# A hybrid layer on one core: order of steps in the first batch and last batches, and small TensorE products by 32 columns

## The edit

- The output products (scores by values, queries by state) and the state products (keys by values) had 128 columns of stationary operand each; now each is four products of 32 columns into four quarters of the partitions, with the same 64 moving columns. The last level's product of 64 columns becomes two of 32.
- In the attention of batches 0 to 7 the first two mixes of the next batch are blended in another order: (1, 0), (2, 0), then both x5 of the second half, then (1, 1), (2, 1); ahead of the first batch the order stays.
- In the first batch a level takes 0.3 of a share of the folding where it took 1.0, a turn of keys 0.3 for 0.5, so that 37 of the 49 folding steps of `woven` stand ahead of the levels for 25; and the low-rank products with their mixes for values, queries and gate come after the first and second of the four k products in place of after the third and fourth group.
- In the attention of batch 0 the products "xl" and the first mix of batch 1 come sooner, between the transposes "zt B" and the projections.

```diff
-    o += halves(1) + [("roundq", 1, "all"), ("S", 0, "b"), ("xl", 1)] + x5["A"] + [("turn", 0)] + blend((1, 0))
-    o += x5["B"] + blend((1, 1), (2, 0), (2, 1))
+    o += halves(1) + [("roundq", 1, "all"), ("S", 0, "b"), ("xl", 1)] + x5["A"] + [("turn", 0)] + (blend((1, 0)) if b < 0 else blends["A"])
+    o += x5["B"] + blend((1, 1), (2, 0), (2, 1)) if b < 0 else mixed["B"]
...
-    share = [{"k": 1.0, "v": 1.0, "ga": 1.0, "w": 1.0, "g": 1.0, "r": 1.0, "A": 1.0, "kt": 0.5}.get(s[1], 0.0)
+    share = [{"k": 1.0, "v": 1.0, "ga": 1.0, "w": 1.0, "g": 1.0, "r": 1.0, "A": 0.3, "kt": 0.3}.get(s[1], 0.0)
...
+def behind(o, step, new):
+    at = o.index(step) + 1
+    return o[:at] + new + o[at:]
...
 def folded_into(main):
...
+    def moved(o, anchor, steps):
+        return behind([s for s in o if s not in steps], anchor, steps)
+
+    low_rank = [[(0, kind, n, c) for n in (3, 0, 4) for kind in kinds]
+                for c in range(NC) for kinds in (("x5",), ("blend", "mix"))]
+    main = moved(main, (0, "k", 0, 1), low_rank[0] + low_rank[1])
+    main = moved(main, (0, "k", 1, 1), low_rank[2] + low_rank[3])
...
+def first_half(main, attention):
+
+    if B == 1:
+        return main + attention
+    early = [(1, "xl", 0), (1, "xl", 1)] + [(1, "x5", 1, c) for c in range(NC)]
+    early += [(1, kind, 1, c) for c in range(NC) for kind in ("blend", "mix")]
+    o = behind(main + [s for s in attention if s not in early], (0, "zt", "B", 0), early[0:1])
+    o = behind(o, (0, "proj", 0, 1, 0), early[1:2])
+    return behind(o, (0, "zt", "B", 1), early[2:])
...
-                                ins = mm(ps[a:a + s, at + s:at + 2 * s], kg[:, h, at:at + s],
-                                         q[:, h, at + s:at + 2 * s], start=True, stop=True)
+                                for r in range(0, s, SUB):
+                                    ins = mm(ps[a + r:a + r + SUB, at + s:at + 2 * s], kg[:, h, at + r:at + r + SUB],
+                                             q[:, h, at + s:at + 2 * s], start=True, stop=True)
...
-                    ins = mm(ps[:, h * DV:(h + 1) * DV], kt[:, h, c, :], v[:, c, h * DV:(h + 1) * DV],
-                             start=True, stop=True)
+                    for a in range(0, P, SUB):
+                        ins = mm(ps[a:a + SUB, h * DV:(h + 1) * DV], kt[:, h, c, a:a + SUB], v[:, c, h * DV:(h + 1) * DV],
+                                 start=True, stop=True)
...
-                        dst = ps[:, (c % 2) * D + h * DV:(c % 2) * D + (h + 1) * DV]
-                        ins = mm(dst, scores[:, h, c, :], v[:, c, h * DV:(h + 1) * DV], start=True, stop=(c == 0))
+                        at = (c % 2) * D + h * DV
+                        for a in range(0, P, SUB):
+                            ins = mm(ps[a:a + SUB, at:at + DV], scores[:, h, c, a:a + SUB], v[:, c, h * DV:(h + 1) * DV],
+                                     start=True, stop=(c == 0))
                         if c >= 1:
-                            ins = mm(dst, qf[:, h, c * P:(c + 1) * P], state[:, c - 1, h, :], start=False,
-                                     stop=True)
+                            for a in range(0, P, SUB):
+                                ins = mm(ps[a:a + SUB, at:at + DV], qf[:, h, c * P + a:c * P + a + SUB],
+                                         state[:, c - 1, h, :], start=False, stop=True)
```

More of the change, by code:

```diff
@@ L175, in woven @@
     return o
+def behind(o, step, new):
+    at = o.index(step) + 1
+    return o[:at] + new + o[at:]
 def folded_into(main):
-    def behind(o, step, new):
-        at = o.index(step) + 1
-        return o[:at] + new + o[at:]
+    def moved(o, anchor, steps):
[4 more added lines that the diff above has]
+    main = moved(main, (0, "k", 1, 1), low_rank[2] + low_rank[3])
     start, end = main.index((0, "wa")) + 1, main.index((0, "s", 0))
@@ L199, in whole_program @@
     until = first.index((0, "zt", "F", 0))
-    o = folded_into(ahead + first[0:until]) + first[until:] + attention_steps(0, 1 if B > 1 else None)
+    o = folded_into(ahead + first[0:until]) + first_half(first[until:], attention_steps(0, 1 if B > 1 else None))
     for b in range(1, B):
@@ L245 @@
 PART = {"low": slice(0, HT), "high": slice(HT, T), "all": slice(0, T)}
-BLENDS = [step[2:] for step in PROGRAM if step[0:2] == (0, "blend")]
+BLENDS = [[step[2:] for step in PROGRAM if step[0:2] == (b, "blend")] for b in range(B)]
 def hybrid_kernel(nc, io, out):
@@ L501, in copied @@
                 "xl": lambda i: (xl_ready, i + 1),
-                "x5": lambda n, c: (mixd_ready, BLENDS.index((n, c)) + 1),
+                "x5": lambda n, c: (mixd_ready, BLENDS[b].index((n, c)) + 1),
                 "wa": lambda: (wa_ready, 1),
@@ L692, in mixed @@
             def mixed(n, c):
-                pool.wait_ge(*after(mixd_ready, BLENDS.index((n, c)) + 1))
+                pool.wait_ge(*after(mixd_ready, BLENDS[b].index((n, c)) + 1))
                 dst = mix[:, MIX_SLOT[n], c, :]
@@ L1475, in mixed @@
             def mixed(n):
-                pe.wait_ge(*after(mix_ready, max(BLENDS.index((n, c)) for c in range(NC)) + 1))
+                pe.wait_ge(*after(mix_ready, max(BLENDS[b].index((n, c)) for c in range(NC)) + 1))
                 return mix[:, MIX_SLOT[n]]
```

## What the kernel has to compute

```python
shifted = jnp.pad(x, ((0, 0), (1, 0), (0, 0)))[:, :-1]
delta = shifted - x
xl = jnp.tanh((x + delta * xp_mu) @ xp_W1.T)
x5 = jnp.einsum('blnr,hnr->blnh', xl.reshape(B, T, 5, -1), xp_W2.reshape(D, 5, -1)) + x_bias
mur, muw, muk, muv, mug = (x5[:, :, i] for i in range(5))
r = (x + delta * mur) @ r_W.T
w = -exp(tanh((x + delta * muw) @ w_A.T) @ w_B.T + w_b)
k = (x + delta * muk) @ k_W.T
v = (x + delta * muv) @ v_W.T
g = tanh((x + delta * mug) @ g_A.T) @ g_B.T + g_b
# per head (4 heads, keys 128 wide, values 64 wide), over the tokens:
#   o_i = q_i (h + u * k_i v_i);  h = h * exp(w_i) + k_i v_i
o = layernorm(o) * gn_w + gn_b
y = (o * silu(g)) @ o_W.T
```

## The kernel as it stood

| | before |
|---|---|
| time, median of three | 1842.77 us |
| profiled execution, its own time | 1836.73 us |
| its span | 1834.9 us |
| TensorE matmul busy | 1724.4 us (94%) |
| TensorE weight load busy | 1230.1 us (67%) |
| VectorE, ScalarE, GpSimd busy | 969.0, 718.9, 669.9 us |
| TensorE's share of the chain that ended last | 73% |
| mean granted TensorE clock | 0.961 |

### Its profile

The page is one execution under the profiler, slowest core; times in us unless marked ns, Lnnn a source line. Parts: engine busy times, 40 slices in busy tenths (PEclk is TensorE's granted clock), DMA queues, the critical chain, the costliest instruction groups (busy, mean ns, idle before and its releaser), DMA issues.

```text
span 1834.9 us, 38186 instructions
## 1 busy us (share of the span) xinstructions
PE 1724.4 (94%) x16020; PEld 1230.1 (67%) x16020; DVE 969.0 (53%) x1982; ACT 718.9 (39%) x1438; POOL 669.9 (37%) x844
## 2 busy tenths in 40 slices
PE   5678999999999999999999999999999999999988
PEld 2467458865588546884579745886468845797457
DVE  3763656355662656536574455635565365733531
ACT  2523462334523355224633346233552345323431
POOL 4633336233432326323263333423353332722110
PEclk9679999999999999999999999999999999999799
DMA  4210000000000000000000000000000000000000
GB/s 161 60 47 12 1 13 3 1 23 13 2 2 1 24 13 3 1 16 8 12 3 1 24 13 2 2 1 24 13 3 1 12 12 1 3 1 12 1 1 12
DMA packets 20377, 25.56 MB, mean 14 GB/s; under 512 B 976, under 2 KB 18928, under 8 KB 20208
## 3 DMA queue, kind: packets, MB, share of 16 engines
q1 hardware_dynamic: 19872, 22.07, 3.6%
q0 software_dynamic: 336, 1.05, 0.2%
HBM read 18.92 MB, written 4.19 MB: 13 GB/s over the span
## 4 chain that ended last, share of the span: by engine, by line
PE 73%; DVE 8%; POOL 6%; ACT 5%; issue 3%; POOLq 0%; DVEq 0%; ACTq 0%
PE ring L1459 17%; PE ring L1444 16%; PE ring L1420 6%; PE ring L1600 5%; PE ring L1430 5%; PE attn_out L1620 4%; PE ring L1558 3%; PE ring L1580 3%; POOL big L724 2%; PE ring L1583 2%; POOL decay_blocks L711 2%; PE ring L1603 2%; PE ring L1534 2%; PE ring L1412 1%; PE ring L1498 1%
## 5 line engine op out<-in xcount | busy, mean ns | idle before, releaser
L1224 DVE TENSOR_REDUCE maxes<-ring 128x2 f32<-128x1024 f32 (+6 forms) x295 | 198.1, 728 | 102.3 <-PE ring L1583 101.4
L672 POOL TENSOR_TENSOR rstd<-mean_var,eps_and_power 128x2 f32<-128x2 f32 x96 | 19.3, 201 | 491.6 <-DVE mean_var L1066 491.6
L1459 PE MATMUL ring<-w_down,big 128*128 128x256 f32 x768 | 172.3, 379 | 0.0
L724 POOL TENSOR_TENSOR big<-big,decay_blocks 128x256 f32<-128x256 f32 x192 | 142.1, 769 | 53.5 <-issue 46.7
L1459 PEld LDWEIGHTS ring<-w_down,big 128*128 128x128 f32 x768 | 144.3, 190 | 18.7
L1157 DVE TENSOR_TENSOR big<-big,decay_blocks 128x256 f32<-128x256 f32 x192 | 143.7, 774 | 1.0
L1600 PE MATMUL ring<-big 32*128 32x512 f32 (+3 forms) x1024 | 130.2, 495 | 4.7 <-issue 2.5
L695 POOL TENSOR_TENSOR mix<-mix,z_t 128x512 f32<-128x512 f32 x80 | 85.2, 1094 | 129.1 <-DVE mix L1113 129.1
L1444 PE MATMUL ring<-maxes,w_mlp 128*128 128x256 f32 x512 | 124.8, 400 | 0.0
L929 ACT ACTIVATE big<-ring,up_bias 128x256 f32<-128x256 f32 x192 | 80.5, 470 | 97.9 <-PE ring L1444 97.9
L1444 PE MATMUL ring<-maxes,w_up 128*128 128x256 f32 x512 | 115.9, 380 | 0.7 <-ACT maxes L871 0.7
(11 more groups left out here) (189 smaller groups left out, 3391.2 us busy)
## 6 DMA issues: line engine op xcount, KB each, us to landing
x_in<-in_x SPq DMA_DIRECT2D x8, 512.0 KB, 3.5
out<-x_z_xb SPq DMA_DIRECT2D x8, 512.0 KB, 3.0
delta<-in_x SPq DMA_DIRECT2D x7, 512.0 KB, 3.5
w_mlp<-in_wm SPq DMA_DIRECT2D x2, 1024.0 KB, 6.3
w_mlp<-in_w_exp_t SPq DMA_DIRECT2D x1, 1028.0 KB, 10.9
v_ones<-in_w_con SPq DMA_DIRECT2D x1, 1024.0 KB, 11.3
w_mlp<-in_low_up SPq DMA_DIRECT2D x1, 1016.0 KB, 7.6
w_attention<-in_low_down SPq DMA_DIRECT2D x1, 1016.0 KB, 8.5
```

The source lines that it names most:

```text
L724: nc.gpsimd.tensor_tensor(kv, kv, dv.unsqueeze(2).to_broadcast([P, T // (2 * s), s]), ALU.mult).then_inc(*one(kg_level))
L1224: nc.vector.tensor_reduce(maxes[:, t % 2, qt, 32 * gs[0] + row:32 * gs[-1] + row + 1:32], banks[:, first:last, lo:hi], AX_X, ALU.max).then ...
L1459: ins = mm(ps[:, a * D:(a + 1) * D], gelu(tag, m)[:, tok:tok + P], wd[:, m, :], start=(m == 0), stop=(m == NF - 1))
```

## Forecast, written ahead of the run

TensorE was taken to set the pace from the second batch on. Savings of 26 us (products), 3 (levels), 2 (earlier mixes) and 2 ("xl") made 33 us less: 1810 us, between 1796 and 1826 us.

## Measured

The kernel now needs 2.8% less time.

The kernel takes 1790.46 us (1784.90 to 1792.01, four runs) for 1842.37 us before on the same chips: a ratio of 0.9715, 95% interval 0.9699 to 0.9731, so some 52.5 us less. In what follows batch 0 is the first batch and batch 1 the second. The new blend order stands in the attention of every batch that has a next one, 0 to 6, and not in the last batches alone.

What follows compares the result with a forecast made beforehand.

Steps and rivals of the forecast that it cites:

- The new blend order is worth nothing either way: Blending the next batch's first two mixes in another order, in the attention, was given no gain and no loss.
- The products: Output and state products by 32 columns, 16 ns each: 3.7 us less per batch, some 26 us with the last level.
- The last level: Its 16 instructions in 1.15 us become twice as many over only two quarters; 0.1 us counted.
- The strongest way to the other side: Quarters do not overlap with 64 moving columns, 35 ns per instruction: outputs and states cost 11.2 us per batch, kernel 1854 us.
- The first batch: Fewer folding steps in the levels, earlier mixes and sooner "xl" products: 7 us less in all.
- The levels: First batch: twelve folding steps of some 0.43 us leave, 5 us; ScalarE and VectorE take them earlier, 3 us left.
- The earlier value product: First batch: the earlier mixes take some 2 us of the 4.19 us ahead of the value product.
- The "xl" products of batch 1: They fill idle time such as the 2.92 us ahead of the projection; rotations behind wait in part: 2 us less.

## Review

### Why the prediction was wrong

**The main cause of the outcome.** Two parts carry most of the gain. The first is the output and state products by 32 columns: with them alone the kernel took 1813.86 us for 1841.28, 27.4 us less by the ratio, of 52.5. In batches 1 to 7 (batch 0 is the first) the outputs take 3.3 to 5.1 us for 6.2 and the states 1.6 for 2.6. The second is the blend order. A blend is VectorE's reading of a low-rank product for the next batch out of its PSUM bank. The order brings 14.5 us alone and 19.5 us on top of the rest, most of it through TensorE's clock: 34 instructions right behind the first blends take 7.79 us at a granted clock of 0.56 before and 4.67 us at 1.00 after. The changes to the first batch bring 9.6 us. 27.4 + 14.5 + 9.6 are 51.5 us, so the parts add up within their intervals. In the timed runs the granted clock over the whole span was 0.955 to 0.963 before and 0.971 to 0.976 after. One minus the granted clock, times the span, is some 78 us before and 49 us after: by this estimate the clock can be up to 29 of the 52 us.

**The step that failed: "The new blend order is worth nothing either way".** In the old order the blend (2, 0) was VectorE's third, in the new one it is the second, so it frees its PSUM bank one blend (0.68 us) sooner. TensorE waits for that bank in the middle of the first attention score products of every batch. The wait in the rows is 0.19 us, the stretch 0.66 us longer, and I took it for all that the order could change. I had not looked at what the clock did next: the four decay products (the first product of the next batch's decay, right behind the scores) took 3.73 us in batch 1 and 1.94 us in batch 0, a difference that stood in the trace before. The forecast had no term for the clock. With the order alone changed the kernel took 1826.11 us for 1841.28, and the clock fell in two of batches 1 to 6 for six. With the whole change and VectorE's first blend done twice, so that the bank came as late as before, the wait (0.23 us) and the drop (five of six batches) came back and the kernel took 1809.68 us. Over all eight profiled kernels the clock fell in 27 of 30 of these batches where TensorE waited for the bank and in 4 of 18 where it did not; in batch 0 it held once and fell once with that wait, and fell once in six without it. So the late bank brings the drop on in most batches. It is neither the only way to it, nor does it do so every time, and what decides the single case stays open.

The Trainium skill describes such a case under "TensorE: Matmul & The Clock Gate", in the section "A second HAM failure mode: psum-queue depth-cycling": as PSUM banks are cycled, very short idle times of TensorE between groups of matmuls make the clock swing between its two levels. The traces agree for the most part: TensorE was busy without a break from 394.0 to the wait of 0.19 us, and the clock was at half 2 us behind that wait; but 4 of the drops came without it.

**The products: the mechanism right, the sum right in part by luck.** I put an instruction of 32 columns with 64 moving columns at 16 ns, between the 10.7 ns measured with 32 moving columns and its double. It took 15 to 17 ns where nothing stopped it (3.26 us for 224, 1.62 for 96). But TensorE then stops for up to 2 us at a time where the profile shows nothing that it waits for: with the products alone these stops come to 9.0 us in batches 1 to 7, and to none before. So these batches saved some 17 us, 2.5 us each, for the 3.2 that I had counted after letting 85% of 3.8 through for fear of VectorE's states and norms. The 27.4 us measured for 26 forecast come out by what the forecast did not have. In the first batch, the outputs, right behind the levels, ran at a low clock with wide products in two of three traces (11.8 us) and take 4.7 to 5.9 us with narrow ones; and in the timed runs the granted clock was 0.960 to 0.967 with the products alone for 0.955 to 0.963 before. The last level was worth nothing, for 0.1 us.

**The strongest way to the other side**, quarters that do not overlap at 35 ns each, did not come about: 17 ns is half of that. Even with its stops the slowest batch has 5.05 us for 224, 23 ns.

**The first batch: near in sum, not in its terms.** The levels got 3.0 us shorter, as forecast (46.3 to 43.3 us from the r products to the turn of the keys), as VectorE had less folding to do there. The earlier value product, counted at 2 us, brought none: it starts at 42.18 us for 45.69, then the gate product waits 4.26 us for ScalarE, which has more of the folding ahead of the levels now, and the r products start at 55.79 us for 55.52. The "xl" products of batch 1 filled idle time as forecast: from the first transpose of the attention to the decay products it is 27.7 us for 29.9. In the profiled execution the clock then fell behind them and took that back (decay products 3.73 us for 1.94). 7 us were forecast; with the changes to the first batch alone the kernel took 9.6 us less, with an interval of 6.1 to 13.1, at a granted clock of 0.960 to 0.965 for 0.955 to 0.963. What makes up the rest is not shown.

### What to carry to other kernels

When TensorE sets the pace, look at the same group of products in several batches: equal instructions at two durations are the clock, and a wait of 0.2 us ahead of them may cost 2 to 3 us behind them. Order the work that frees PSUM banks by which bank TensorE takes next, even where the wait in the profile looks too small to matter. And a product of 128 stationary and only 64 moving columns is worth splitting into four quarters (here 3.3 to 5.1 us for 6.2, for the same output), while one of 64 columns split in two gained nothing. Read such a gain in every batch, as three of seven held a stop of 1.1 to 1.5 us that the others did not. And when a sum comes out, check its terms too: here stops of TensorE and the clock made up for each other.

### What the runs showed of the hardware

The granted clock fell to half behind a stretch in which TensorE was busy for 3.08 of 3.27 us. Busy share alone did not keep it up: in the first batch the wide state and output products were busy 22.83 of 25 us at a clock of 0.57, and the narrow ones 16.76 of 25 us at 0.99. Of the eight traces, the wide products had 0.57 twice and 0.82 once, and narrow ones 0.80 to 0.99, so this is a tendency and not a rule.

Splitting helps because a product of 128 stationary columns in fp32 and 64 moving ones took 0.11 us per instruction, whereas the same kind of product with 256 moving columns took 0.23 us for four times the moving work (16 in 3.6 us): with 64, the moving columns did not set its time. Four quarters took 15 to 17 ns each, 0.07 us together, though each instruction was 0.22 us long by the profile: they overlap. The Trainium skill, in "TensorE: Matmul & The Clock Gate", section "Part 3: Packing small matmuls — row/col tiling", says that products in different column groups of the array run at the same time; the trace agrees by these numbers. Its section "LDWEIGHTS (loading the stationary operand)" says that a weight load takes time by its columns. The trace agrees in the direction only: the mean weight load of the outputs was 0.20 us long with 128 columns and 0.11 us with 32, well over a quarter. Two halves of 32 for one product of 64 took the same time as the one (32 instructions in 1.09 us, 16 in 1.15).

Long runs of such short products did not always keep going: in the outputs of batch 4 TensorE stopped for 1.49 us at a granted clock of 1.00, with no other engine or bank shown as the reason. All five traces with narrow products have such stops in batches 1 to 7, 6.8 to 9.0 us in all; the three with wide products have none, 0.4 and 0.6 us.
